# Gathering fewer than 128 rows for two embedding fields, and allowing indices out of range for a third

### Which function is being tuned?

```python
idx = x + OFFSETS[None, :]
sv = sigmoid(sparse_var * 15.0);  sv = where(sv > 0.001, sv, 0.0)
embed_x = emb_table[idx] * sv                                # 16384 x 39 x 64
trans = einsum('bfi,foi->bfo', embed_x, Wt) + bt
sum_f = trans.sum(axis=1)
fm = 0.5 * sum(sum_f * sum_f - (trans * trans).sum(axis=1), axis=-1, keepdims=True)
lin = lin_table[idx].sum(axis=1) + lin_bias
h = embed_x.reshape(B, -1)                                   # 2496 wide
for W, b, g, be in ((W1, b1, g1, be1), (W2, b2, g2, be2), (W3, b3, g3, be3)):   # 400 wide each
    h = relu((h @ W + b) * (BN_INV * g) + be)
return sigmoid(squeeze(lin + fm + h @ Wout + bout, axis=1))
```

### What was edited?

In even tiles the gather of field 0 covers partitions 0 to 126 (127 rows), and that of field 1 covers partitions 0 to 111 (112 rows). The 17 rows that are left are fetched one by one from SyncE's queue, by indices from the new input `rx_tail`, and they count on a semaphore of their own, for which TensorE waits ahead of chunk 0 of an even tile. In the loop SyncE waits for the first chunk of the even tile to be used, fetches the 17 rows for the next even tile, and then goes on to the 96 rows of the odd tile. The gathers of field 2, in all tiles, are issued with `oob_is_err=False`; all other gathers keep the default. In every tile the table indices are what they were.

```diff
--- before.py
+++ after.py
@@ -52,6 +52,11 @@
 ACT_BLOCK = P // REGS - 1
 
 
+SHORT = {0: P - 1, 1: P - 16}
+QUIET_FIELD = 2
+TAIL = sum(P - n for n in SHORT.values())
+
+
 LIN, TSQ, SSQ, MLP, PARTS = 0, CHUNKS, 2 * CHUNKS, 2 * CHUNKS + 1, 2 * CHUNKS + 2
 
 C_ID, C_OFF, C_COEF, C_END = 0, P, P + F, P + F + PARTS
@@ -62,7 +67,8 @@
     return range(CF * c, min(CF * (c + 1), F))
 
 
-def deepfm_kernel(nc, table, rx, rx_hw, consts, gate, w1, wt, bt, w2, w3, gain, bias, beta, wout, scalars, out):
+def deepfm_kernel(nc, table, rx, rx_hw, consts, gate, w1, wt, bt, w2, w3, gain, bias, beta, wout, scalars,
+                  rx_tail, out):
     TILES = rx.shape[1] // F
     PAIR_LOOPS = (TILES - 2) // 2
     FIELD_ROWS = table.shape[0] // F
@@ -133,6 +139,7 @@
         out_in = sem("out_in")
         rows_in = [[sem(f"rows_in{s}_{c}") for c in range(CHUNKS)] for s in range(2)]
         hw_rows_in = sem("hw_rows_in")
+        tail_rows_in = sem("tail_rows_in")
         stored = sem("stored")
 
         first_index = sem("first_index")
@@ -174,6 +181,17 @@
                 eng.dma_start(rows[p:p + 1, 1, HW_FIELD // 2, 0:EW],
                               table[bass.ds(at + HW_FIELD * FIELD_ROWS, 1), :]).then_inc(hw_rows_in, 16)
 
+        def fetch_tails(eng, regs, even):
+
+            eng.load(regs[0:TAIL], rx_tail[bass.ds(even, 1), 0:TAIL])
+            j = 0
+            for f, n in SHORT.items():
+                for p in range(n, P):
+                    at = eng.snap(regs[j], min_val=0, max_val=FIELD_ROWS - 1)
+                    eng.dma_start(rows[p:p + 1, 0, f // 2, f % 2 * EW:(f % 2 + 1) * EW],
+                                  table[bass.ds(at + f * FIELD_ROWS, 1), :]).then_inc(tail_rows_in, 16)
+                    j += 1
+
         block = ctx.enter_context(nc.Block())
 
         @block.sync
@@ -187,11 +205,15 @@
             sp.dma_start(rx_sb[:, 2 * F:TILES * F], rx[:, 2 * F:TILES * F]).then_inc(rest_idx_in, 16)
             regs = [sp.alloc_register(f"sp_index{j}") for j in range(REGS)]
 
+            fetch_tails(sp, regs, 0)
             for b in range(ACT_BLOCK):
                 load_indices(sp, regs, 0, b)
                 fetch_rows(sp, regs, b, range(REGS))
             with sp.Fori(0, PAIR_LOOPS) as i:
 
+                sp.wait_ge(gather_ready, i * (2 * CHUNKS) + 1)
+                sp.sem_inc(fetches_begun, 1)
+                fetch_tails(sp, regs, i + 1)
                 sp.wait_ge(gather_ready, (i + 1) * (2 * CHUNKS))
                 sp.sem_inc(fetches_begun, 1)
                 for b in range(ACT_BLOCK):
@@ -208,9 +230,11 @@
                 for f in fields_of(c):
                     if slot == 1 and f == HW_FIELD:
                         continue
+                    n = SHORT.get(f, P) if slot == 0 else P
                     pool.indirect_dma_start(
-                        rows[:, slot, f // 2, f % 2 * EW:(f % 2 + 1) * EW], None, table,
-                        bass.IndirectOffsetOnAxis(ap=index[:, slot, f:f + 1], axis=0),
+                        rows[0:n, slot, f // 2, f % 2 * EW:(f % 2 + 1) * EW], None, table,
+                        bass.IndirectOffsetOnAxis(ap=index[0:n, slot, f:f + 1], axis=0),
+                        oob_is_err=f != QUIET_FIELD,
                     ).then_inc(rows_in[slot][c], 16)
 
 
@@ -238,6 +262,9 @@
 
                     pe.wait_ge(hw_rows_in, uses * (16 * P))
                     n -= 1
+                if slot == 0 and c == 0:
+
+                    pe.wait_ge(tail_rows_in, uses * (16 * TAIL))
                 pe.wait_ge(rows_in[slot][c], uses * (16 * n))
                 bank = x_ps[(slot * CHUNKS + c) % 2]
                 for j in range(CP):
@@ -571,6 +598,8 @@
         "beta": np.stack([asnp(L0_rec_be1), asnp(L0_rec_be2), asnp(L0_rec_be3)]),
         "wout": asnp(L0_rec_Wout).reshape(-1),
         "scalars": np.concatenate([asnp(L0_rec_lin_bias), asnp(L0_rec_bout)]),
+        "rx_tail": np.pad(np.concatenate(
+            [asnp(r_x).reshape(P, B // P, F)[n:, 0::2, f] for f, n in SHORT.items()]).T, ((0, 0), (0, REGS - TAIL))),
     }
     arrays = {n: np.ascontiguousarray(a) for n, a in arrays.items()}
     nc = bacc.Bacc("TRN2", target_bir_lowering=False, num_devices=1)
```

### What does the profiler show before the change?

The page is one execution under the profiler, slowest core; times in us unless marked ns, Lnnn a source line. Parts: engine busy times, 40 slices in busy tenths (PEclk is TensorE's granted clock), DMA queues, the critical chain, the costliest instruction groups (busy, mean ns, idle before and its releaser), DMA issues.

```text
span 6183.2 us, 75486 instructions
## 1 busy us (share of the span) xinstructions
PE 4545.2 (74%) x15872; PEld 2690.6 (44%) x15872; DVE 1561.9 (25%) x3978; ACT 625.0 (10%) x1795; POOL 4650.4 (75%) x4932
## 2 busy tenths in 40 slices
PE   5777777777777777777777777777777777777777
PEld 3444444444444444444444444444444444444444
DVE  2222222222222222222222222222222222222222
ACT  0110101101011111011010111101011010110111
POOL 7777777777777777777777777777777777777776
PEclk9888888889888988888888888888888898888888
DMA  4111111111111111111111111111111111111111
GB/s 113 27 28 27 27 28 27 28 27 27 28 27 27 27 27 28 27 27 27 27 28 27 27 27 28 28 27 27 27 27 28 27 27 27 27 28 27 27 28 23
DMA packets 177671, 182.59 MB, mean 30 GB/s; under 512 B 95908, under 2 KB 97092, under 8 KB 176964
## 3 DMA queue, kind: packets, MB, share of 16 engines
q0 software_dynamic: 157696, 164.32, 17.6%
q1 hardware_dynamic: 13728, 10.32, 0.6%
q10 hardware_dynamic: 5924, 5.27, 0.3%
HBM read 179.49 MB, written 0.07 MB: 29 GB/s over the span
## 4 chain that ended last, share of the span: by engine, by line
POOL 61%; issue 21%; DMA 7%; DVE 6%; PE 3%; ACTq 1%; POOLq 0%; DVEq 0%; ACT 0%
POOL rows L211 61%; DMA rows<-table,index 7%; PE x_ps L245 2%; DVE t_ps L325 2%; DVE xT L319 1%; DVE z L347 1%; DVE h_ps L345 1%; PE y_ps L272 1%; ACTq L167 0%; DVE index L340 0%; PE h_ps L255 0%; ACTq L174 0%; POOLq L227 0%; DVE parts L330 0%; DVEq L340 0%
## 5 line engine op out<-in xcount | busy, mean ns | idle before, releaser
L211 POOL DMA_INDIRECT rows<-table,index x4928 | 4650.2, 944 | 1505.7 <-issue 1447.9
L255 PE MATMUL h_ps<-w_sb,xT 128*128 128x464 f32 x5120 | 2703.9, 612 | 206.8 <-DVE xT L319 204.1
L257 PEld LDWEIGHTS t_ps<-wt_sb,xT 128*128 128x128 f32 x5120 | 1050.8, 205 | 1156.2 <-issue 1156.2
L245 PE MATMUL x_ps<-const_sb,rows 128*128 128x128 f32 x2560 | 472.9, 314 | 1395.0 <-DMA rows<-table,index 1394.5
L319 DVE TENSOR_TENSOR xT<-x_ps,gate_sb 128x512 f32<-128x512 f32 x640 | 442.7, 692 | 3840.3 <-PE x_ps L245 3830.2
L255 PEld LDWEIGHTS h_ps<-w_sb,xT 128*128 128x128 f32 x5120 | 888.9, 212 | 412.7 <-issue 219.3
L272 PE MATMUL y_ps<-w_sb,hT 100*128 100x400 f32 x2048 | 1039.2, 668 | 28.6 <-ACT hT L453 27.8
L257 PE MATMUL t_ps<-wt_sb,xT 128*128 128x128 f32 x5120 | 1043.4, 288 | 0.0
L245 PEld LDWEIGHTS x_ps<-const_sb,rows 128*128 128x128 f32 x2560 | 305.8, 154 | 1503.4 <-DMA rows<-table,index 1482.8
L441 ACT ACTIVATE t_ps<-t_ps 128x512 f32<-128x512 f32 x640 | 372.5, 582 | 4804.0 <-DVE t_ps L325 4804.0
L272 PEld LDWEIGHTS y_ps<-w_sb,hT 100*128 100x128 f32 x2048 | 496.5, 254 | 410.6 <-issue 249.1
(11 more groups left out here) (25 smaller groups left out, 287.1 us busy)
## 6 DMA issues: line engine op xcount, KB each, us to landing
rows<-table SPq DMA_DIRECT2D x6144, 0.3 KB
rows<-table,index POOLq DMA_INDIRECT x4928, 2.5
rows<-table ACTq DMA_DIRECT2D x2048, 0.3 KB
w_sb<-w SPq DMA_DIRECT2D x5, 928.0 KB, 21.5
rx_sb<-rx SPq DMA_DIRECT2D x1, 2457.0 KB
bt_sb<-bt ACTq DMA_DIRECT2D x1, 1280.0 KB, 7.7
wt_sb<-wt SPq DMA_DIRECT2D x1, 1280.0 KB, 15.4
w_sb<-w ACTq DMA_DIRECT2D x2, 625.0 KB
```

Source lines behind the costliest of these rows:

```text
L211: pool.indirect_dma_start(rows[:, slot, f // 2, f % 2 * EW:(f % 2 + 1) * EW], None, table, bass.IndirectOffsetOnAxis(ap=index[:, slot, f:f ...
L245: last = nc.tensor.transpose(bank[:, j, :], rows[:, slot, k, 1:1 + 2 * E], identity)
L255: nc.tensor.matmul(h_ps[slot][:, 0:H1], xT[:, buf, j, :], w1_sb[:, k, :], start=(k == 0), stop=(k == PAIRS - 1))
L257: last = nc.tensor.matmul(t_ps[buf][:, P * j:P * (j + 1)], xT[:, buf, j, :], wt_sb[:, k, :], start=True, stop=True)
```

### How long did it take before?

| | |
|---|---|
| time, median of 2 runs | 6187.23 us (6186.37 to 6188.09) |
| span of the profiled execution | 6183.2 us, 75486 instructions |
| GpSimd busy | 4650.4 us, 75% |
| TensorE matmul busy | 4545.2 us, 74% |
| VectorE busy | 1561.9 us, 25% |
| ScalarE busy | 625.0 us, 10% |
| DMA, mean | 30 GB/s |
| chain that ended last | GpSimd 61%, issue 21%, DMA 7%, VectorE 6%, TensorE 3% |

### What did the forecast say?

It took GpSimd's gathers to bound the kernel, with their issue 6155.9 of 6183.2 us. From 6187 us it took off 4 us for the rows moved and added nothing for the rest: 6183 us, range 6168 to 6250.

### Did it help?

Change in run time: +1.6%.

The kernel got slower: 6290.76 us (6289.75 to 6291.76, 2 runs) against 6187.23 us, a ratio of 1.0165 with a 95% interval of 1.0149 to 1.0182. That is 103.5 us more, and above the predicted range.

A forecast was written before the change was run, and what follows sets the result against it.

The forecast's parts named there:

- what bounds the kernel: GpSimd's gathers, busy time plus issue, fill 6155.9 of 6183.2 us, so only what changes the length of a gather counts.
- the price of a gather by its rows: In 64 even tiles, 17 fewer gathered rows at up to 7.4 ns each: 8 us at most, half taken, 4 us gained.
- the way to the slower side: 127 rows all go to one DMA engine and GpSimd is held while it drains: 165 us more, 6352 us; one in ten.
- the smaller loss: In GpSimd's gathers, longer descriptor work on an odd count of rows costs some time, within 2%; chance about one in four.
- the setting for indices out of range: On 128 gathers of field 2, it leaves the number of rows alone and was given no effect on the time.
- SyncE has room for 17 fetches: On SyncE's queue, 17 more fetches take 10.6 us of 36.3 us idle before a burst, leave 25 us, and lie off the path.

### Why was the prediction wrong?

**The main cause.** The gather of 127 rows keeps GpSimd busy for 2.56 us, where one of 128 rows takes 0.944. GpSimd sets the pace of this kernel, so the 64 such gathers add 64 x 1.62 = 103.4 us, and the measured loss is 103.5 us. With that gather as the only part of the change the kernel took 1.0165 times as long as before (1.0148 to 1.0182), the same ratio as the full change. With 128 rows there and the rest of the change kept it took 1.000 times as long (0.9991 to 1.001), and with 126 rows in place of 127, 1.0007 times (0.9998 to 1.0017).

**The reason.** GpSimd's time for a gather follows the rows that fall on one DMA engine, m. In a kernel whose gathers took thirty different counts from 2 to 127 rows, it was 0.85 us + 0.0135 us x m, within 0.03 us for all thirty. A gather is dealt out over as many engines as the largest number up to 16 that divides its rows; the sizes of the packets show this for all thirty counts. 128 rows are 8 on each of 16, and the trace has 16 packets of 8 rows; 126 are 9 on each of 14, with 14 packets of 9 rows; 127 is prime, so m is 127. The Trainium skill, "DMA: Bandwidth & Descriptors", section "Why a DMA increments its semaphore by 16 and not by 1", states this rule of division and names 127; the packets here agree with it.

**Right: what bounds the kernel.** The prediction said that only what lengthens or shortens a gather counts. The gathers' busy time rose by 104.5 us and the span of the profiled execution by 104.4 us, while GpSimd's idle time stayed at 1505.6 us.

**Wrong: the price of a gather by its rows.** This is the step that failed. The prediction spread the 944 ns over 128 rows, 7.4 ns each, and took 1 row off one gather and 16 off the other, for a gain of 4 us, half of the 8 us that this gives. Rows in total are not what the time goes by. 112 rows (7 on each of 16 engines) took 0.93 to 0.94 us, like 128 (8 on each), so the 16 rows given away won nothing that shows in the time of the kernel; and the single row taken from field 0 raised m from 8 to 127. What that does to the gather stood in the sum at nothing, where it measured 103.5 us.

**Wrong in its price and its cause: the way to the slower side.** The prediction did name that 127 rows don't divide over 16 engines and all go to one. It then had GpSimd held while that engine drains, for 3.5 us a gather and 165 us in all, and gave this and anything else above 2% one chance in ten. GpSimd isn't held by the drain: in the long gather that runs from 3035.17 to 3037.73 us, no DMA engine moved a packet from 3036.11 us to its end, and what moved until then belonged to the gather before. The 127 rows and their padding moved from 3038.42 to 3041.23 us, beside the next gathers, the rows in 8 packets of about 0.29 us and not 32 of 0.110 us. So the time is spent before the transfer starts. That the price, 2.6 us more a gather against 1.62 measured, was of the right size is luck. Nearer to the mechanism was the smaller loss that the prediction put at one in four, by longer descriptor work on an odd count. But odd isn't the mark: 121 rows took 1.01 us and 33 rows 0.91, while 122 rows took 1.67. That this time is the writing of m entries for each of the engines in step is what the padding suggests (15 x 127 entries of 4 bytes) and what the same time for 122 and 61 rows fits; no run took that work apart.

**Right: the setting for indices out of range costs nothing.** The gathers with that setting took 0.94 to 0.96 us, and the kernel with them and without the 127-row gather ran at 1.000 of the time before.

**Right: SyncE has room for 17 fetches.** The prediction had them take 10.6 us of 36.3 us idle. Over all 63 pairs SyncE's wait was 2300.3 us before and 1737.5 us after, 36.5 and 27.6 us a pair, in a pair that had become 1.6 us longer, so they took 36.5 + 1.6 - 27.6 = 10.5 us. The price was sized well, and the fetches lay off the path, as the kernel with them and 128 rows in field 0 shows.

**The range.** It ended at 6250 us, below the 6290.76 us measured, though the loss, 1.65%, stayed within the 2% that had most of the chance. The prediction saw that 127 rows lose the split over 16 engines, which the other counts of the change don't, but took it for an unlikely aside. How the counts divide (128 = 16 x 8, 112 = 16 x 7, 127 prime) deserved the main weight, since it multiplies the rows on one engine by 16 (8 to 127), where the rows in total fell by 1.

### What carries over to other kernels?

Where GpSimd's gathers bound a kernel, look at the rows on one DMA engine and not at the rows of the gather: 127 rows took 2.56 us, 128 took 0.944, 126 took 1.01, and even 16 rows took 0.86. Giving a few rows to another queue wins almost nothing, since about 0.85 us of a gather here, and the 0.30 us of issue behind it, are there whatever its size. What loses time is a count without a large divisor; what would win it, by the same numbers, is one gather fewer, which no run here tried. When a group's mean moves by 21 ns, open it in order of time before reasoning on it: here 64 of 4928 instructions carried all of it.

### What was not expected of the hardware?

- Two gathers of very different size take the same time if the same number of rows falls on an engine: 122 rows 1.67 us and 61 rows 1.67 us.
- A gather on fewer than 16 engines gives the others padding: 127 rows came with 120 packets of up to 64 bytes beside its 8 packets of data, and 126 rows with 2 packets of 36 bytes beside 14.
- The floor is high: 2 rows took 0.88 us, 93% of the 0.944 us for 128.
